# A graph-attention layer: two buffers for the transposed adjacency and for z, and a product moved behind an aggregation

## The diff under test

The transposed adjacency `adjT`, whose tile has three parts of which the usual run uses one, takes part 0 for even pairs and part 1 for odd ones; the exact run, which is entered only if the inputs need it, keeps all three parts and its waits. `z` gets one buffer for each tile of a pair. SyncE turns the adjacency of pair k-1 in step k, behind the transposes of the sums; before, it turned that of pair k-2 at the head of the step. TensorE's product P7 goes from the end of the first half to the start of the second: the order is four products, the aggregation of tile t, three products (P7, P3, P4), the aggregation of tile u.

```diff
-        z = sb("z", [P, D], F32)
+        z = sb("z", [P, 2, D], F32)
...
+        def adjT_parts(run, k):
+
+            return slice(0, ADJ_PARTS) if run.exact else slice(k % 2, k % 2 + 1)
...
                 def turn_adj(i, k):
                     queue_ready()
                     adj_converted(run, i, k)
-                    if k >= 1:
+                    if run.exact and k >= 1:
                         sp.wait_ge(sig.agg_u_done, done(run, i, k - 1))
+                    elif k >= 2:
+                        sp.wait_ge(sig.agg_u_done, done(run, i, k - 2))
+                    turned = adjT_parts(run, k)
                     sp.dma_start_transpose(
-                        adjT[:, 0:run.parts, :, :, :].rearrange("p a t c r -> p (a t c) r"),
+                        adjT[:, turned, :, :, :].rearrange("p a t c r -> p (a t c) r"),
...
-                    if live(k - 2):
-                        turn_adj(i, k - 2)
                     if live(k - 3):
                         store(i, k - 3, 1)
...
                     if live(k + 1):
                         turn_sums(i, k + 1)
+                    if live(k - 1):
+                        turn_adj(i, k - 1)
                     if live(k + 3) and k + 3 >= 2:
...
                 def scale_rows(i, k, t, agg_done):
...
-                    if 2 * k + t >= 1:
-                        dve.wait_ge(sig.sum_ready, tile_done(run, i, k, t) - 1)
-                    dve.tensor_tensor(z[:, :].rearrange("p (h f) -> p h f", f=F),
+                    if k >= 1:
+                        dve.wait_ge(sig.sum_ready, tile_done(run, i, k - 1, t))
+                    dve.tensor_tensor(z[:, t, :].rearrange("p (h f) -> p h f", f=F),
...
                     multiply(t_left[:, :], A12, M2, False, sig.p2_done)
+
+                def project_second_half(i, k):
                     pe.wait_ge(sig.mixed_seeded, done(run, i, k))
                     m_ready(k, M7)
-                    multiply(u_bank, F5, M7, False, sig.p7_done)
-
-                def project_second_half(i, k):
+                    multiply(u_left[:, k % 2, :], F5, M7, False, sig.p7_done)
                     pe.wait_ge(sig.rest_turned, done(run, i, k, 32))
...
-                                    last = pe.matmul(agg[:, half, :], adjT[:, adj_part, t, c, :],
+                                    last = pe.matmul(agg[:, half, :], adjT[:, adjT_parts(run, k).start + adj_part, t, c, :],
```

More of the change, by code:

```diff
@@ L374, in step @@
                     if k in range(LOOP_FROM, LOOP_FROM + UNROLL):
-                        for count in (done(run, i, k), done(run, i, k + 1), done(run, i, k - 3),
+                        for count in (done(run, i, k), done(run, i, k + 1), done(run, i, k - 2 if run.exact else k - 3),
                                       tile_done(run, i, k - 3, 1), tile_done(run, i, k - 2, 0),
@@ L378, in step @@
                             sp.compute_val(count)
-                        for back in (1, 2):
-                            sp.compute_val(exact_done(i, k - back, 2) if run.exact else done(run, i, k - back, 2))
-                    if live(k - 2):
-                        turn_adj(i, k - 2)
+                        sp.compute_val(exact_done(i, k - 1, 2) if run.exact else done(run, i, k - 1, 2))
                     if live(k - 3):
@@ L500, in add_x @@
                     pool.wait_ge(sig.elu_ready, tile_done(run, i, k, t))
-                    pool.tensor_tensor(x_ring[:, k % RING, t, :], x_ring[:, k % RING, t, :], z[:, :], ALU.add).then_inc(
+                    pool.tensor_tensor(x_ring[:, k % RING, t, :], x_ring[:, k % RING, t, :], z[:, t, :], ALU.add).then_inc(
                         sig.sum_ready, 1)
@@ L646, in elu_exp @@
                         act.wait_ge(sig.elu_ready, tile_done(run, i, k, t) - 1)
-                    act.activation(g[:, :], z[:, :], ACT.Relu, scale=-1.0).then_inc(sig.g_neg_ready, 1)
+                    act.activation(g[:, :], z[:, t, :], ACT.Relu, scale=-1.0).then_inc(sig.g_neg_ready, 1)
                     act.wait_ge(sig.g_neg_ready, tile_done(run, i, k, t))
@@ L937, in elu @@
                     dve.wait_ge(sig.g_exp_ready, tile_done(run, i, k, t))
-                    dve.scalar_tensor_tensor(out=z[:, :], in0=g[:, :], scalar=-1.0, in1=z[:, :], op0=ALU.add,
+                    dve.scalar_tensor_tensor(out=z[:, t, :], in0=g[:, :], scalar=-1.0, in1=z[:, t, :], op0=ALU.add,
                                              op1=ALU.max).then_inc(sig.elu_ready, 1)
```

## What the kernel has to compute

```python
# x: (32, 512, 1024) f32, adj: (32, 512, 512) int32 of 0 and 1, W: (1, 1024, 1024), a: (1, 16, 128, 1)
h = jnp.maximum(_layernorm(x, axis=-1), 0.0)
Wh = jnp.matmul(h, W)                                   # 16 heads of 64
Wh1 = jnp.matmul(Wh, a[:, :, :F, :]); Wh2 = jnp.matmul(Wh, a[:, :, F:, :])
e = jax.nn.leaky_relu(Wh1 + Wh2, negative_slope=0.2)    # one value for each row and head
att = jax.nn.softmax(jnp.where(adj == 0, -9e15, e), axis=-1) * adj
h_prime = jnp.matmul(att, Wh)
out = x + jax.nn.elu(h_prime)
```

## Where the time went without the edit

| what | value |
|---|---|
| time, median of three | 1753.53 us |
| profiled execution: time, span | 1752.75 us, 1750.9 us |
| PE (TensorE matmul) busy | 1640.2 us, 94% |
| DVE (VectorE) busy | 1539.4 us, 88% |
| ACT (ScalarE) busy | 1053.8 us, 60% |
| POOL (GpSimd) busy | 836.5 us, 48% |
| mean granted TensorE clock | 0.984 of full speed |
| DMA queue 1 | 74.6% of 16 engines' span |

### One profiled run, no edit

The page is one execution under the profiler, slowest core; times in us unless marked ns, Lnnn a source line. Parts: engine busy times, 40 slices in busy tenths (PEclk is TensorE's granted clock), DMA queues, the critical chain, the costliest instruction groups (busy, mean ns, idle before and its releaser), DMA issues.

```text
span 1750.9 us, 24406 instructions
## 1 busy us (share of the span) xinstructions
PE 1640.2 (94%) x7426; PEld 719.8 (41%) x7426; DVE 1539.4 (88%) x2077; ACT 1053.8 (60%) x1544; POOL 836.5 (48%) x1163
## 2 busy tenths in 40 slices
PE   2699999999999999999999999999999999999993
PEld 1244444444444444444444444444444444444441
DVE  7689999899898889989988989988989898999972
ACT  4355566666665666666656666665666666666652
POOL 1044454454455355455445445544445545554533
PEclk9899999999999999999999999999999999999997
DMA  5586777887887887888788688769778777867751
GB/s 198 115 180 150 175 172 179 197 189 174 191 197 166 181 199 167 179 196 191 173 183 189 173 196 195 168 180 197 163 184 199 186 170 199 197 163 186 175 127 68
DMA packets 593338, 309.25 MB, mean 177 GB/s; under 512 B 542864, under 2 KB 542864, under 8 KB 593040
## 3 DMA queue, kind: packets, MB, share of 16 engines
q1 hardware_dynamic: 592016, 303.11, 74.6%
q10 hardware_dynamic: 1152, 4.19, 0.6%
HBM read 105.91 MB, written 67.11 MB: 99 GB/s over the span
## 4 chain that ended last, share of the span: by engine, by line
POOL 34%; issue 32%; DVE 13%; PE 10%; SPq 3%; DMA 2%; ACT 1%; POOLq 1%; DVEq 0%; ACTq 0%
POOL x_ring L501 15%; PE u_left L1043 4%; POOL floor L459 4%; POOL rstd L438 4%; PE agg L1098 3%; POOL var_eps L430 3%; POOL den L496 2%; DVE stats L776 2%; POOL root L435 2%; PE mixed L1043 2%; SPq L355 2%; DMA hT_lo<-blocks 1%; DVE blocks L790 1%; DVE z L931 1%; SPq L350 1%
## 5 line engine op out<-in xcount | busy, mean ns | idle before, releaser
L501 POOL TENSOR_TENSOR x_ring<-x_ring,z 128x1024 f32<-128x1024 f32 x128 | 360.4, 2815 | 418.7 <-DVE z L938 418.7
L1098 PE MATMUL agg<-wh,adjT 128*128 128x512 f16 x2048 | 466.5, 381 | 17.9 <-DMA adjT<-adj_b 13.9
L1043 PE MATMUL u_left<-m_hi,hT_hi 128*128 128x512 f16 x1024 | 392.5, 383 | 39.7 <-ACT mixed L592 17.0
L1043 PE MATMUL u_left<-m_lo,hT_hi 128*128 128x512 f16 x1024 | 391.8, 383 | 0.0
L1043 PE MATMUL u_left<-m_hi,hT_lo 128*128 128x512 f16 x1024 | 391.8, 383 | 0.0
L563 ACT ACTIVATE blocks_hi<-blocks 128x1024 f16<-128x1024 f32 (+1 forms) x192 | 227.8, 1187 | 179.3 <-DVE blocks L793 179.1
L1098 PEld LDWEIGHTS agg<-wh,adjT 128*128 128x128 bf16 x2048 | 197.1, 98 | 273.5 <-DVE z L931 25.6
L801 DVE TENSOR_TENSOR blocks<-blocks,blocks_hi 128x1024 f16<-128x1024 f32 (+1 forms) x192 | 264.2, 1377 | 0.1
L647 ACT ACTIVATE g<-z 128x1024 f32<-128x1024 f32 x128 | 131.6, 1028 | 219.2 <-DVE z L931 218.9
L931 DVE TENSOR_TENSOR z<-agg,factor 128x1024 f32<-128x1024 f32 x128 | 156.1, 1220 | 119.0 <-POOL x_ring L501 105.3
L430 POOL TENSOR_TENSOR var_eps<-mv,eps_col 128x2 f32<-128x2 f32 x64 | 65.3, 1020 | 399.8 <-DVE mv L783 399.8
(11 more groups left out here) (89 smaller groups left out, 2232.1 us busy)
## 6 DMA issues: line engine op xcount, KB each, us to landing
x_ring<-in_x SPq DMA_DIRECT2D x64, 1024.0 KB, 6.0
out<-x_ring SPq DMA_DIRECT2D x128, 512.0 KB, 3.1
adj_in<-in_adj SPq DMA_DIRECT2D x64, 512.0 KB, 4.1
wh<-in_L_gnn_W ACTq DMA_DIRECT2D x8, 512.0 KB, 9.2
hT_hi<-blocks_hi SPq DMA_TRANSPOSE x192, 5.0
hT_lo<-blocks SPq DMA_TRANSPOSE x192, 4.8
x_ring<-in_L_gnn_a SPq DMA_DIRECT2D x1, 1024.0 KB, 6.9
adjT<-adj_b SPq DMA_TRANSPOSE x64, 3.9
```

The source lines that it names most:

```text
L501: pool.tensor_tensor(x_ring[:, k % RING, t, :], x_ring[:, k % RING, t, :], z[:, :], ALU.add).then_inc(sig.sum_ready, 1)
L1043: last = pe.matmul(bank, hT_part[:, slot, c, :], m_part[:, m, c, :], start=(start and c == 0 and hT_part is hT_hi and m_part is m_hi), sto ...
L1098: last = pe.matmul(agg[:, half, :], adjT[:, adj_part, t, c, :], wh[:, k // PER_BATCH % 2, part, c, half * BANK:(half + 1) * BANK], start=( ...
```

## Expected

Bound before: a loop through VectorE, GpSimd and ScalarE, TensorE just behind at 25.04 us a pair and the bound afterwards. Savings of 20 + 8 + 11 = 39 us gave 1714 us, range 1697 to 1738 us.

## Timing with the edit

New time over old: 0.969, so faster.

The changed kernel takes 1698.49 us (median of four, 1698.08 to 1699.5) against 1753.05 us of the kernel before in the same runs: a ratio of 0.969, 95% interval 0.9673 to 0.9707. The profiled execution took 1699.5 us with a span of 1697.7 us, 53.2 us shorter than before.

The account below looks back on a forecast made before the run.

Parts of the forecast that it names:

- The main cause: z: VectorE's scaling of tile u waits 1.73 us a pair for GpSimd's addition; two buffers remove this, making TensorE the bound.
- The steady pairs: Undisturbed pairs of the loop: at most 0.6 us a pair saved, counted as 0.4 us for some 50 pairs, 20 us.
- The first pairs: First eight or so pairs, with extra VectorE work: can keep more of the 1.73 us, 8 us saved.
- The end: Last pair: aggregation's 8.05 us wait for its transposed adjacency and last scaling's 2.20 us wait for z; 11 us saved.
- The fifth product's move: Moving the fifth product behind the aggregation hides its wait for the seeded bank; already supposed in TensorE's 25.04 us.
- The way to a slower kernel: Earlier adjacency transpose, 1.58 us of issue, delays ScalarE and VectorE; later fifth product squeezes the addition: about 1770 us; slower 0.06.

## Review

### Why the prediction was right, and which term was too small

The direction and the range were right: 1714 us with 1697 to 1738 us was given, 1698.49 us was measured, 1.5 us from the fast edge. The forecast gain was 39 us; measured were 54.6 us.

**The main cause: z.** Before, VectorE's scaling of tile u waited 1.73 us a pair on average until GpSimd had added tile t out of the one z, and since VectorE works through its list in order, this wait sat in the loop that set the period of 25.63 us a pair. It was predicted that a second buffer takes it away and makes TensorE the bound. With the second z alone, put into the kernel before, the time fell from 1754.31 to 1706.34 us and undisturbed pairs ran at 25.04 us; with the single z put back into the full change the wait returned (78.1 us in 45 pairs), the period was 25.64 us and the time 1750.12 us. Of the 54.6 us the second z by itself thus brings 48.0 us, each against the kernel before in its own rounds.

**The steady pairs: mechanism right, size too small.** The prediction read off the trace that TensorE without gaps needs 25.04 us a pair, so that 0.6 us could be saved, then counted 0.4 us for 50 pairs, 20 us. Measured were 37.2 us over the 54 pairs behind the first five: each undisturbed pair reached 25.04 us, 0.59 us less, or 32 us over 54 pairs. Of the other 5 us about 4.5 us come from the three boundaries of the loop, which runs 12 pairs a trip; they were not counted. At the first, the boundary pair and the two behind it took 28.18 + 25.63 + 26.01 = 79.82 us before and 26.79 + 24.62 + 25.03 = 76.44 us after, 3.38 us less where three times 0.59 us would be 1.77 us; at the other two it was 3.2 us each. Without the first three of the 54, which the prediction counted with the first pairs, the term came to 33.8 us over 51 pairs. This is the term that was mis-sized. No row called for holding back a third of the 0.6 us: by the trace before, VectorE's loop without the wait lay at 25.63 - 1.73 = 23.90 us, over 1 us below TensorE's 25.04 us, and after the change VectorE still waits for TensorE, 36.2 us in 46 pairs.

**Why 1.73 us of wait is worth 0.59 us.** Between VectorE's loop without the wait and the old period stands TensorE's own 25.04 us. VectorE's loop came out nearer to it than the 23.90 us: with the second z alone, the pair at 573.26 us, just behind a loop boundary, took 24.27 us with only 0.2 us of VectorE idle. Its product with `a_sum` took 1.65 us there instead of 1.215 us, as it now overlaps GpSimd's addition. Most of the rest of the wait has become idle time of VectorE, in the changed kernel ahead of the addition that follows P7.

**The first pairs: right in kind, 8 us counted for the first eight, 10.3 us measured.** The first five carry an extra VectorE instruction (2.27 us), so VectorE stays the bound, and they fell from 27.56 to 26.19 us, 6.8 us in all; the next three, which the 54 pairs above hold too, gave 3.4 us. With 1.71 us of wait gone these five pairs gained only 1.37 us each, as the product with `a_sum`, 1.215 us before, took 1.64 us in them.

**The end: right, 11 us counted, 10.4 us measured.** From the scaling of the sixtieth pair to the end of the span, 104.26 us became 93.85 us. But the two causes do not add. With the second z alone the end got 2.7 us shorter, with the second adjacency buffer and P7's move but a single z 3.1 us, with all three 10.4 us: while one of the two waits stands it hides much of what the other gives.

**The fifth product's move: what was said of it is not borne out.** The prediction had the fifth product, P7, hide its wait for the bank that ScalarE seeds by going behind the aggregation. In the kernel before that wait was only 5.7 us from 400 to 1700 us. With P7 put back and the rest kept the kernel took 1701.67 us, a ratio to before of 0.9696 (0.968 to 0.9712) against 0.969 (0.9673 to 0.9707), and TensorE waited 0.2 us for that bank from 400 to 1640 us. The faster loop had already taken the wait away.

**What the prediction did not see: the move needs the earlier adjacency.** It brings the aggregation of tile t forward by one product (2.59 us). With the adjacency's single buffer and old place in SyncE's queue, but two z buffers and P7 moved, the kernel took 1724.19 us, 17.9 us more than with z alone: at the loop's boundaries the transpose came late, the aggregation waited 3.03, 4.43 and 2.52 us for it, and around the first of these waits the granted clock fell from 1.00 to 0.84 and 0.85 of full speed, over 11 us.

**The way to a slower kernel did not come about.** It was feared that the adjacency's transpose, ahead of that of the last blocks, would delay ScalarE's normalisation, the block sums and VectorE, and that the later P7 would leave too little time for the addition behind it. ScalarE's normalisation does wait longer, 67.9 us in 48 pairs from 400 to 1640 us, where it was 36.6 us in 37 from 400 to 1700 us. But the delay hardly passes on: VectorE's block sums waited for the normalisation six times, 1.7 us in all, and TensorE, in that stretch, neither for these nor for the addition. Nor could the 1.58 us of issue alone, which is less than the 1.73 us, outweigh it by half a microsecond a pair, as the 1770 us supposed.

### What to carry to other kernels

Where an in-order engine waited in each round for a buffer that another engine drains, a second buffer was worth the distance from the period before to the next engine's own time, 25.63 - 25.04 us, and not the length of the wait, 1.73 us. That distance came in full, as TensorE's gapless time could be read from the trace and VectorE kept some idle time. Work moved earlier on the bounding engine needs all that it consumes earlier too; here the move without that cost 17.9 us: check the queue that brings its operands where that queue stops, at loop boundaries and at the end. Two waits that stand one behind the other are to be taken away together; each alone showed about 3 us of the 10.4 us at the end.

### What the runs showed of the hardware

GpSimd's addition of z to x and VectorE's instructions with two inputs in SBUF lengthen each other. In the changed kernel VectorE no longer waits for the addition, so its product with `a_sum` can now overlap it. Instructions of that line, before and then after (duration in ns, min/median/max):

```profile
L854 DVE TENSOR_TENSOR right<-right,a_sum x64: 1207/1215/1304, 75.9 to 1703.3; 128x1024 f32<-128x1024 f32 x64
```

```profile
L860 DVE TENSOR_TENSOR right<-right,a_sum x64: 1209/1502/1649, 75.9 to 1661.4; 128x1024 f32<-128x1024 f32 x64
```

The median grew from 1.215 to 1.502 us. With the second z alone it stayed at 1.215 us, as VectorE there waits for the aggregation just ahead of this product and meets the addition only in some pairs (up to 1.650 us). In the changed kernel's timeline GpSimd shows the other side, first the addition of tile t and then that of tile u:

```profile
603.77 3.26 POOL L507 TENSOR_TENSOR x_ring<-x_ring,z 128x1024 f32<-128x1024 f32 x1 [1.90 <-DVE z L944]
...
612.46 2.36 POOL L507 TENSOR_TENSOR x_ring<-x_ring,z 128x1024 f32<-128x1024 f32 x1 [2.74 <-DVE z L944]
```

The first starts at 603.77 us, 0.16 us behind a two-input VectorE instruction (603.61 to 604.83 us), and takes 3.26 us; the second starts under the row statistics, which read one tensor, and takes 2.36 us. The product with `a_sum` began at 606.62 us, while the first addition ran until 607.03 us. The Trainium skill, SBUF — State Buffer, section "Who interferes with whom", says that a VectorE instruction with two SBUF inputs contends with a GpSimd instruction that reads SBUF, and that the order of issue decides which of them blocks. The rows agree: in each of the two overlaps the later one was lengthened, by 0.90 and 0.29 us. So a removed wait gave a part of its 1.73 us back: 0.29 us in a usual pair, where TensorE is the bound and it costs nothing, and 0.42 us in the first five, where VectorE is the bound and it does.

SyncE stops where the loop of 12 pairs goes back to its start. In the kernel before, with the second z alone, and with two z buffers and P7 moved but the adjacency as before, its next instruction came 5.3 to 7.2 us behind the branch at each of the three boundaries. Behind the fourth branch, where the loop is left, it came 0.05 us later. No semaphore that the profile shows ended these stops. What the stop is made of was not tried.
